# A two-layer vision tower on one core: the expert rows are added back inside the second attention

**Profiler page.** One profiled execution on the slowest core, in us unless ns is written; L12 is line 12 of the kernel. 1 busy time (PEld: TensorE's weight loads), 2 busy tenths in 40 slices (PEclk: granted clock), 3 DMA queues, 4 the chain that ended last, 5 costly groups with the idle time before them and its releaser, 6 DMA issues. The chain is left out here.

```text
span 2230.6 us, 48813 instructions
## 1 busy us (share of the span) xinstructions
PE 1724.0 (77%) x17458; PEld 1298.4 (58%) x17475; DVE 1230.8 (55%) x2346; ACT 1002.2 (45%) x1518; POOL 530.7 (24%) x525
## 2 busy tenths in 40 slices
PE   8999937999995600999999999960189999962664
PEld 6888724656654500888888888850146666631442
DVE  5888846877874150333333333335556666637774
ACT  6767524666652220333333333310135555434784
POOL 3323232222210077000000000027712122201552
PEclk9999958999997555999999999985589999986998
DMA  8400021111111063101010010113211111100002
GB/s 276 147 2 2 1 68 32 29 34 30 34 25 43 1 229 120 30 28 38 28 37 28 28 38 28 33 39 104 81 39 50 38 49 41 47 29 32 0 0 76
DMA packets 109078, 112.24 MB, mean 50 GB/s; under 512 B 15472, under 2 KB 100992, under 8 KB 108672
## 3 DMA queue, kind: packets, MB, share of 16 engines
q1 hardware_dynamic: 102656, 93.32, 13.6%
q0 software_dynamic: 6272, 16.85, 2.3%
HBM read 56.03 MB, written 31.53 MB: 39 GB/s over the span
## 5 line engine op out<-in xcount | busy, mean ns | idle before, releaser
L1616 DVE TENSOR_REDUCE at_MX<-at_BANKS 128x4 f32<-128x1024 f32 (+1 forms) x224 | 269.1, 1221 | 96.6 <-PE at_BANKS L1255 96.0
L2193 DVE SCALAR_TENSOR_TENSOR moe_XN<-moe_P,moe_XN 128x512 f32<-128x512 f32 x144 | 99.6, 692 | 360.2 <-PE moe_P L2057 360.2
L1035 ACT ACTIVATE at_PT<-at_BANKS 128x1024 f32<-128x1024 f32 (+1 forms) x256 | 225.5, 917 | 117.8 <-PE at_BANKS L1288 117.4
L1973 ACT ACTIVATE moe_XN<-moe_P 128x512 f32<-128x512 f32 x144 | 86.0, 597 | 324.8 <-PE moe_P L2057 324.8
L1947 POOL DMA_INDIRECT moe_XN<-moe_ys,moe_SLOTI x66 | 63.1, 955 | 621.9 <-DMA moe_ys<-moe_YB 602.1
L2070 PE MATMUL moe_PY<-moe_W2H,moe_XN 128*128 x1152 | 201.8, 274 | 2.3 <-DVE moe_XN L2197 2.3
L2057 PE MATMUL moe_P<-moe_XN,moe_W1H 128*128 128x256 f16 x1152 | 197.7, 274 | 3.2 <-DVE moe_XN L2186 1.5
L2057 PE MATMUL moe_P<-moe_XN,moe_W3H 128*128 128x256 f16 x1152 | 197.4, 273 | 0.0
L2070 PE MATMUL moe_PY<-moe_W2L,moe_XN 128*128 x576 | 157.7, 274 | 0.0
L2057 PE MATMUL moe_P<-moe_XN,moe_W1L 128*128 128x256 f16 x576 | 157.6, 274 | 0.0
L2057 PE MATMUL moe_P<-moe_XN,moe_W3L 128*128 128x256 f16 x576 | 157.4, 273 | 0.0
(11 more groups left out here) (379 smaller groups left out, 4266.8 us busy)
## 6 DMA issues: line engine op xcount, KB each, us to landing
tok_X<-in_x SPq DMA_DIRECT2D x48, 256.0 KB, 4.0
moe_RAW<-in_w SPq DMA_DIRECT2D x12, 1024.0 KB, 6.2
moe_xs<-tok_ZERO SPq DMA_DIRECT2D x36, 256.0 KB, 2.8
moe_XG<-moe_xs SPq DMA_DIRECT2D x36, 256.0 KB, 2.7
moe_ys<-moe_YB SPq DMA_DIRECT2D x36, 256.0 KB, 2.2
at_QS<-at_RH SPq DMA_DIRECT2D x128, 32.0 KB
at_QS<-at_RH SPq DMA_DIRECT2D x64, 64.0 KB, 2.6
at_KS<-at_RKH SPq DMA_DIRECT2D x64, 64.0 KB, 2.5
```

What stands on the lines that cost most here:

```text
L1035: nc.scalar.activation(PT[:, p % 4, :, 0:w_], slots.at(f"T{p}")[:, :, 0:w_], ACT.Exp, scale=SCALE).then_inc(pt, 1)
L1616: nc.vector.tensor_reduce(out, src, AX.X, ALU.max).then_inc(mx, 1)
L1973: nc.scalar.activation(SG[:, fp % 2], P13[:, fp % 2], ACT.Silu, scale=1.0 / WS).then_inc(sg, 1)
L2193: nc.vector.scalar_tensor_tensor(out=GF[:, fp % 2], in0=P13[:, 2 + fp % 2], scalar=1.0 / WS, in1=SG[:, fp % 2], op0=ALU.mult, op1=ALU.mult ...
```

**Timings so far.**

| | us |
| --- | --- |
| time, median of 3 runs (2236.42 to 2238.89) | 2238.59 |
| the profiled execution, its own time | 2232.36 |
| its span in the trace | 2230.6 |
| PE busy in the span | 1724.0 |
| DVE busy | 1230.8 |
| ACT busy | 1002.2 |
| POOL busy | 530.7 |

**Computes.**

```python
h = tok(x, learnable_weights)                  # (16, 256, 256)
h = concatenate([cls_tok, h], axis=1)          # (16, 257, 256)
h = h + attn0(layernorm(h), ...)               # 16 query heads on 4 key heads, rotary
h = h + experts(layernorm(h), ...)             # 4 experts, each row takes its best 2
h = h + attn1(layernorm(h), ...)               # 16 heads, causal, ALiBi, biases
h = h + ffn(layernorm(h), ...)                 # quantized weights and activations

def experts(x, router_w, router_b, w1, w3, w2):
    xf = x.reshape(T, d)                       # T = 16 * 257 rows
    probs = softmax(xf @ router_w + router_b)
    top_p, top_i = top_k(probs, 2)
    top_p = top_p / sum(top_p)
    gates = zeros((T, 4)).at[arange(T), top_i].add(top_p)
    h = silu(xf @ w1[e]) * (xf @ w3[e])        # for each expert e
    out = sum over e of gates[:, e] * (h @ w2[e])
```

**Patch.** Experts no longer gathers and adds; it ends when its last block has landed in DRAM (SyncE waits for the stores). The second attention gathers the class rows and image 0 at its start, image 1 in its first setup step, and later images in its steps, five images ahead of the pipeline's centre. VectorE adds the rows of an image, takes its statistics, and after a square root on ScalarE works out its scales, four images ahead. The orders of the images' work on all engines and the bank plan are changed as well.

```diff
-PLACE1 = {"0": "OT TX VP", "01": "S6 SUMS T4", "1": "CLS KP Y", "2": "STC", "23": "S0 S5 S7 T1 T3 T7", "3": "PROJ", "45": "S1 S4 T0 T2 T5 T6", "5": "MAX"}
-ORDER1 = "S0@1 S1@1 SUMS@-1 PROJ@2 T0@0 STC@0 OT@-1 CLS@1 T1@0 T2@0 KP@2 T3@0 S4@1 T4@0 T5@0 S5@1 S6@1 T6@0 S7@1 TX@3 Y@-1 T7@0 VP@2 MAX@1"
+PLACE1 = {"0": "Y", "01": "S0 S1 S5 T0 T2 T5", "1": "TX", "2": "CLS OT", "23": "S4 S6 T7", "3": "KP PROJ STC", "4": "MAX", "45": "S7 SUMS T1 T3 T4 T6", "5": "VP"}
+ORDER1 = "PROJ@2 S0@1 SUMS@-1 CLS@1 T0@0 STC@0 T1@0 OT@-1 T2@0 KP@2 T3@0 S1@1 T4@0 T5@0 S4@1 T6@0 S5@1 S6@1 S7@1 Y@-1 T7@0 TX@3 VP@2 MAX@1"
...
+            YS, SLOTI, GAB = chosen
+            YG = s.sb("YG", [P, 2, 2, 2, D], F32)
...
+            def expert_rows(m):
+                par = m % 2
+                if m >= 2:
+                    pool.wait_ge(both_rows, 2 * m - 1)
+                elif m == 1:
+                    pool.wait_ge(both_rows, 1)
+                for t in range(2):
+                    for a in range(2):
+                        at = bass.IndirectOffsetOnAxis(ap=SLOTI[:, a, 2 * m + t:2 * m + t + 1], axis=0)
+                        pool.indirect_dma_start(out=YG[:, par, t, a, :], out_offset=None, in_=YS[:, :], in_offset=at).then_inc(yg[par], 16)
+
+            def cls_expert_rows():
+                for a in range(2):
+                    at = bass.IndirectOffsetOnAxis(ap=SLOTI[0:B, a, CLS:CLS + 1], axis=0)
+                    pool.indirect_dma_start(out=YG[0:B, 1, 0, a, :], out_offset=None, in_=YS[:, :], in_offset=at).then_inc(yg[1], 16)
+
             if causal:
+                cls_expert_rows()
+                expert_rows(0)
                 pool.memset(AUG[:], 0.0).then_inc(k_zero, 1)
             else:
                 pool.memset(ONE1[:], 1.0).then_inc(one, 1)
...
             def first(n):
+                if causal and n == -3:
+                    expert_rows(1)
...
             def causal_step(n):
-                if alive(n + 2):
-                    queries_low(n + 2)
                 if alive(n + 1):
                     cls_values(n + 1, (n + 1) % 2)
                 if alive(n + 2):
                     keys_low(n + 2)
+                    queries_low(n + 2)
                 if alive(n + 3):
                     normal_low(n + 3)
                     add_bias(n + 3)
+                if alive(n + 5):
+                    expert_rows(n + 5)
...
-            st.scalar(nc, act)
+            def deviations(m):
+                c = slice(CLS, NT) if m < 0 else slice(2 * m, 2 * m + 2)
+                act.wait_ge(measured, 4 * m + 8)
+                nc.scalar.activation(st.STD[:, c], st.VAR[:, c], ACT.Sqrt).then_inc(roots, 1)
+
+            if causal:
+                deviations(-1)
+                deviations(0)
...
+                if causal:
+                    act.wait_ge(nmr, m + 2)
                 after(act, xl, m)
...
             def first(n):
+                if n == (-3 if causal else -2):
+                    weights_high()
                 if n == -2:
-                    weights_high()
...
                 if alive(n + 3):
                     normal(n + 3)
                 if alive(n):
+                    exp_pair(n, 0)
                     exp_cls(n, n % 2)
-                    exp_pair(n, 0)
+                    exp_pair(n, 1)
                 if alive(n - 1):
                     out_high(n - 1)
                 if alive(n):
-                    exp_pair(n, 1)
                     exp_pair(n, 2)
+                    exp_pair(n, 3)
                 if alive(n + 2):
+                    keys_high(n + 2)
                     queries_high(n + 2)
-                    keys_high(n + 2)
-                if alive(n):
-                    exp_pair(n, 3)
+                if alive(n):
                     exp_pair(n, 4)
                     exp_pair(n, 5)
                     exp_pair(n, 6)
+                if alive(n + 4):
+                    deviations(n + 4)
+                if alive(n):
+                    exp_pair(n, 7)
                 if alive(n + 3):
                     normal_keep(n + 3, (n + 1) % 2)
                 if alive(n):
-                    exp_pair(n, 7)
                     sums_out(n)
...
             def causal_step(n):
+                if alive(n + 2):
+                    project_queries(n + 2, n % 2)
                 if alive(n + 1):
                     scores(n + 1, 0)
-                    scores(n + 1, 1)
                 if alive(n - 1):
                     turn_sums(n - 1)
-                if alive(n + 2):
-                    project_queries(n + 2, n % 2)
+                if alive(n + 1):
+                    cls_scores(n + 1, (n + 1) % 2)
                 if alive(n):
                     turned(n, 0)
                     turned_cls(n)
+                    turned(n, 1)
                 if alive(n - 1):
                     turn_out(n - 1)
-                if alive(n + 1):
-                    cls_scores(n + 1, (n + 1) % 2)
-                if alive(n):
-                    turned(n, 1)
+                if alive(n):
                     turned(n, 2)
                 if alive(n + 2):
                     project_keys(n + 2, n % 2)
                 if alive(n):
                     turned(n, 3)
                 if alive(n + 1):
-                    scores(n + 1, 4)
+                    scores(n + 1, 1)
                 if alive(n):
                     times_values(n, n % 2, 0)
                     turned(n, 4)
                     turned(n, 5)
                 if alive(n + 1):
+                    scores(n + 1, 4)
+                if alive(n):
+                    times_values(n, n % 2, 1)
+                    turned(n, 6)
+                if alive(n + 1):
                     scores(n + 1, 5)
-                if alive(n):
-                    times_values(n, n % 2, 1)
-                if alive(n + 1):
                     scores(n + 1, 6)
                 if alive(n):
-                    turned(n, 6)
+                    times_values(n, n % 2, 2)
                 if alive(n + 1):
                     scores(n + 1, 7)
-                if alive(n):
-                    times_values(n, n % 2, 2)
+                if alive(n - 1):
+                    project_out(n - 1)
+                if alive(n):
+                    turned(n, 7)
                 if alive(n + 3):
                     turn_normal(n + 3)
-                if alive(n - 1):
-                    project_out(n - 1)
-                if alive(n):
-                    turned(n, 7)
                 if alive(n + 2):
                     project_values(n + 2, n % 2)
...
-            st.vector(nc, dve)
-            nc.vector.scalar_tensor_tensor(out=NMR[:], in0=st.MEAN[:], scalar=-1.0, in1=st.RSTD[:], op0=ALU.mult, op1=ALU.mult).then_inc(nmr, 1)
+            if not causal:
+                st.vector(nc, dve)
+                nc.vector.scalar_tensor_tensor(out=NMR[:], in0=st.MEAN[:], scalar=-1.0, in1=st.RSTD[:], op0=ALU.mult, op1=ALU.mult).then_inc(nmr, 1)
+
+            def row_tiles(m):
+
+                return [(CLS, B, 1, 0)] if m < 0 else [(2 * m + t, P, m % 2, t) for t in range(2)]
+
+            def add_experts(m):
+
+                dve.wait_ge(yg[1 if m < 0 else m % 2], 32 if m < 0 else 64 * (m // 2 + 1) + 32 * (m % 2))
+                for i, rows, buf, t in row_tiles(m):
+                    ins = nc.vector.scalar_tensor_tensor(out=H[0:rows, i, :], in0=YG[0:rows, buf, t, 0, :], scalar=GAB[0:rows, 0, i:i + 1], in1=H[0:rows, i, :],
+                                                         op0=ALU.mult, op1=ALU.add)
+                ins.then_inc(first_row, 1)
+                dve.wait_ge(first_row, m + 2)
+                for i, rows, buf, t in row_tiles(m):
+                    nc.vector.scalar_tensor_tensor(out=H[0:rows, i, :], in0=YG[0:rows, buf, t, 1, :], scalar=GAB[0:rows, 1, i:i + 1], in1=H[0:rows, i, :],
+                                                   op0=ALU.mult, op1=ALU.add).then_inc(both_rows, 1)
+
+            def row_statistics(m):
+
+                c = slice(CLS, NT) if m < 0 else slice(2 * m, 2 * m + 2)
+                dve.wait_ge(both_rows, 1 if m < 0 else 2 * m + 3)
+                for i, rows, buf, t in row_tiles(m):
+                    ins = nc.vector.bn_stats(ST[:, i, :], H[:, i, :])
+                ins.then_inc(measured, 1)
+                step = 4 * (m + 1)
+                dve.wait_ge(measured, step + 1)
+                nc.vector.tensor_tensor(st.MEAN[:, c], ST[:, c, 1], ST[:, c, 4], ALU.add)
+                nc.vector.tensor_tensor(st.DIFF[:, c], ST[:, c, 1], ST[:, c, 4], ALU.subtract)
+                nc.vector.tensor_tensor(st.VAR[:, c], ST[:, c, 2], ST[:, c, 5], ALU.add).then_inc(measured, 1)
+                dve.wait_ge(measured, step + 2)
+                nc.vector.tensor_tensor(st.DIFF[:, c], st.DIFF[:, c], st.DIFF[:, c], ALU.mult)
+                nc.vector.tensor_scalar(st.VAR[:, c], st.VAR[:, c], 1.0 / D, EPS, ALU.mult, ALU.add).then_inc(measured, 1)
```

(117 more changed lines are left out.)

**Predicted.** Between experts and attention a serial chain of 33 gathers, adds and statistics sets the time; in steady images TensorE does. 2238.6 - 86 + 18 + 5 = 2175.6 us; predicted 2176 us, range 2152 to 2206.

**Outcome.** New time over old: 0.9739, so faster.

The changed kernel takes 2179.84 us (median of 4 runs, 2178.81 to 2181.33) against 2237.51 us before (4 runs, 2235.91 to 2238.89): a ratio of 0.9739, 95% interval 0.9718 to 0.976, some 57.7 us saved. The profiled execution spans 2177.0 us, 53.6 us less than before.

The account below looks back on a forecast made before the run.

Parts of the forecast that it names:

- 86 us won between the stages: Between experts and second attention: attention starts about 86 us earlier, 82.8 us of adding plus the first wait.
- 18 us given back in the setup: Attention's setup: about 8 us for the first three tiles' gathers, plus sums and later fetches in crowded steps; 18 us charged.
- The added work fits under TensorE at 0.3 us an image, 5 us in all: Steady images: added work fits under TensorE, but in-order queues sometimes stall it; 0.3 us an image, 5 us over 15.
- The work of an image: Added per steady image: about 5 us on VectorE, about 5 us on GpSimd, 2.6 us of table loads on ScalarE.
- the way to a slower kernel: Steady images: roots, table loads and adds all on the chain, 7.5 us an image, about 2283 us; chance of slower 0.04.

**Why the prediction was right, and where its terms were off.**

The main cause of the saving is that the loop that gathered, added and measured 33 tiles left the serial path between the two stages. From the experts' last copy to attention's first instruction the trace shows 94.94 us before and 5.66 us in the changed kernel, and 5.66 us again with the fetch moved but the old order of work kept; where only the order was changed and the loop stayed, it is 94.84 us and the time is 1.0008 of before (0.9994 to 1.0022). The forecast was 2176 us, and 2179.84 us were measured.

- **86 us won between the stages.** Measured 89.3 us. The 82.8 us of adds were read rightly from the trace; the waits before the first add and behind the last statistics were worth 6.5 us more, not some 3.
- **18 us given back in the setup** (attention's start, up to the kept maxima of image 0). Measured 25.3 us, the largest miss of a term, 7 us too low. Its reasons were right in kind (gathers, class rows and image 0 ahead of the bias rows, image 1 in the crowded steps), but it counted the durations of the added operations and not what they meet. A VectorE operation of 128 partitions by 2 elements took 7.44 us beside a 6.94 us clearing on GpSimd; with the clearing moved to ScalarE it took 0.42 us and the setup fell by 7.1 us. And GpSimd's bias operations stand behind a wait for the class rows, which now come only after their fetch: with the bias operations put first, the setup fell by 12.5 us. The two gains overlap, as both changes together gave 13.8 us. The remaining 11.5 us were not taken apart by a run; in the trace with both changes 6.7 us of them lie where VectorE waits for the rows of image 1 and adds them.
- **The added work fits under TensorE at 0.3 us an image, 5 us in all.** Measured 5.2 us over the 15 steps from one image's kept maxima to the next. That the size came out is luck, and the forecast's reason, stalls of in-order queues by the added work, is little of it. An image in the even part takes 22.05 us instead of 21.84, and these 0.21 us come from the new order: with the order alone changed it takes the same 22.05 us, and the 15 steps 2.5 us more than before. Another 2.3 us are a first step of 23.01 us instead of 20.72, in which TensorE was busy 20.95 us at a mean granted clock of 0.89 (19.41 us at 0.97 before) and idle 2.06 us instead of 1.31. With the same work of an image and only GpSimd's clearing cut into eight pieces, this step took 20.76 us at 0.98, and the 15 steps 326.93 us, 3.0 us more than before and not 5.2. Nor does the work fit in any order, as the forecast took for granted. With the fetch moved but the old order and bank plan kept, an image took 23.6 to 25.8 us, and the whole 2209.68 us. TensorE waited there for VectorE to free a bank, 1.3 us an image (11.8 us over some nine images), and in six of eleven images it ran at a mean granted clock of 0.87 or 0.93. So the order and the bank plan are worth 30 us here, though they are worth nothing by themselves.
- **The work of an image.** About 5 us were put on VectorE and GpSimd each and 2.6 us on ScalarE; against the same order without it, an image carries 3.6, 3.6 and 2.8 us more. The two table loads of 1.283 us an image are there, and TensorE lists no wait in the steady part; the way to a slower kernel, 7.5 us an image all on the path, did not come about.
- **What was not in the sum.** The last images took 1.2 us more and the feed-forward 3.5 us in the profiled run. The latter is not owed to the moved fetch as such: with the order alone changed it took 237.5 us, as in the changed kernel (237.6), and with the clearing on ScalarE and the fetch moved 234.2 us (234.1 before). Why it varies was not tried.

The terms partly cancel: 3 us too little won, 7 us too little given back. That the sum comes within 5 us of the measured time is owed in part to this.

**What to carry to other kernels.**

A stage in which one engine chain runs 33 small steps while TensorE idles can be fed piecewise into the next stage, if that stage is bound by another engine; but the next stage's order and buffers must be planned again with the added work in them, since 30 of the 58 us here hang on that. In a setup, price new work by what it runs beside, not by its own duration alone: look for small VectorE operations with durations far above their size, and for cheap work that queues behind a wait that has become longer.

**What the runs showed of the hardware.**

A VectorE operation of 0.16 us took 7.44 us beside GpSimd's clearing of 6.94 us and ended just after it; cutting that clearing into eight instructions changed nothing (7.73 us beside a run of 7.22 us). The same operation with one element a partition took 0.15 us at 1500.81 us in the changed kernel, inside another clearing of GpSimd (1499.71 to 1501.55 us). That other clearing does hold up the operation when it has more elements: in the kernel before, a `tensor_scalar` with 33 elements a partition took 1.30 us beside it (the three operations of that shape ahead of it 0.2 us each) and ended at 1582.61 us, just after it (1582.58 us). DVE, then POOL, in the trace of the kernel before:

```profile
1581.31 1.30 DVE L470 TENSOR_SCALAR at_MEAN<-at_MEAN 128x33 f32<-128x33 f32 x1
```

```profile
1580.77 1.81 POOL L841 MEMSET at_AUG<- 128x2056 f16 x1 [8.46 <-POOLq L66]
```

The "SBUF — State Buffer" page of the Trainium skill, section "Who interferes with whom", says that a `tensor_scalar` in a two-port mode and GpSimd exclude each other for a whole instruction. The "VectorE: DVE Perf Modes" page of the Trainium skill, section "Mode 2×_2P — use both read ports for one tensor", asks for an outermost dimension of more than one element that is even, or odd and equal on both sides. The traces agree on the exclusion and on that condition (2 and 33 elements waited, 1 did not), but not on the length. In the changed kernel the wait began during a gather's issue (1527.59 us), went on across the boundary to the clearing (1528.02 us) and, with the clearing cut, across seven boundaries between its pieces. It ended with the last clearing, although GpSimd went on at once with a copy (1534.89 us). Why it ended there and not at an earlier boundary was not tried.

Other pairs slow each other down too. The key rows, a `tensor_tensor` of 2.3 us, took 5.09 us beside GpSimd's two-input operations (1518.44 to 1520.82 us). A gather's issue, 0.95 us when nothing is beside it, took 2.82 us there and ended 0.8 us after the key rows (1523.80 against 1522.98 us); in the kernel with the bias operations first another took 1.88 us and again ended 0.8 us after them (1510.02 against 1509.18 us). No run was made to try the cause of these.

TensorE's granted clock in the kernel with the fetch moved and the old order kept was 1.00 in five of eleven images (23.58 us each) and a mean of 0.87 or 0.93 in the other six (25.0 to 25.8 us), with a wait of 0.9 us for the same read in each; in an image of the changed kernel, where TensorE was idle 0.03 us, it was 1.00.
